# Cross-attention and a mixture of experts: batch 1's attention products in another order around the router

### What does this kernel compute?

```python
q, k, v = ln(x) @ Wq.T + bq, ctx @ Wk.T + bk, ctx @ Wv.T + bv
attn = softmax(q k / sqrt(8))                   # per head, over 32 rows
x = x + (attn @ v) @ Wo.T + bo
xn = rmsnorm(ln(x)) * norm_scale
vals, idx = top_k(xn @ wg + bg, 4)              # router
gate_full = softmax(vals) spread over 16 experts
h = xn @ w1 + b1                                # per expert, 2 x 128 columns
a, b = minimum(h[..., ::2], 7), clip(h[..., 1::2], -7, 7)
s = a * sigmoid(1.702 * a) * (b + 1)
y = ln(x) + sum_e gate_full[e] * (s @ w2 + b2)  # the ffn has a residual of its own
x = x + y
```

### Which lines change?

On TensorE the shifts 4 to 7 each move up, shift 7 ahead of batch 0's second output product; batch 1's values move ahead of the transposes for the router; one of the three warm-up matmuls there goes; expert 2's even half stands beside its odd half, ahead of the gates. On GpSimd the bias of x is added in three pieces instead of two, the first ahead of the maxima; the second power of batch 0's second norm moves ahead of two small operations on b1. On ScalarE the casts of the first weights are distributed otherwise between the exponentials, and the second half of step 0's clamp moves behind the first Gelu, with step 1's Gelu ahead of two casts.

```diff
-            def add_bias(b):
-                if b:
-                    pool.wait_ge(xl1_made, T)
-                else:
+            def add_bias(i):
+                b, lo, hi = NORM_STEPS[i]
+                if b == 0:
                     pool.wait_ge(xl_made, T)
-                nc.gpsimd.tensor_tensor(x_sb[:, b], x_sb[:, b],
-                                        row_sb[:, 0:D].unsqueeze(1).to_broadcast([P, T, D]),
+                pool.wait_ge(xl1_made, T)
+                nc.gpsimd.tensor_tensor(x_sb[:, b, lo:hi], x_sb[:, b, lo:hi],
+                                        row_sb[:, 0:D].unsqueeze(1).to_broadcast([P, hi - lo, D]),
                                         ALU.add).then_inc(xb_made, 1)
...
             power(2)
+            pool.wait_ge(rows_in, 32)
+            add_bias(0)
             spread_maximum(0)
             spread_maximum(1)
             spread_maximum(2)
             spread_maximum(4)
             spread_maximum(5)
-            pool.wait_ge(rows_in, 32)
-            add_bias(0)
+            add_bias(1)
             spread_maximum(6)
             spread_maximum(7)
...
             power_12(0)
+            power_12(1)
             pool.wait_ge(b1_in, 16)
             nc.gpsimd.tensor_scalar(b1p[:], b1_sb[:, E:2 * E], 1.0, None, ALU.add).then_inc(b1p_made, 1)
             nc.gpsimd.tensor_scalar(lmb[:], b1_sb[:, E:2 * E], -1.0, LIMIT, ALU.mult, ALU.add).then_inc(lmb_made, 1)
-            power_12(1)
             for e in range(4):
                 split(e)
-            add_bias(1)
+            add_bias(2)
...
-            for e in range(3):
+            exponential(4)
+            high_half(0)
+            exponential(5)
+            high_half(1)
+            high_half(2)
+            exponential(6)
+            high_half(3)
+            exponential(7)
+            high_half(4)
+            keep_x1(0)
+            high_half(5)
+            keep_x1(1)
+            for e in range(6, 9):
                 high_half(e)
-            exponential(4)
-            high_half(3)
-            exponential(5)
-            for e in range(4, 7):
-                high_half(e)
-            exponential(6)
-            keep_x1(0)
-            exponential(7)
-            keep_x1(1)
-            high_half(7)
-            high_half(8)
             high_part(0)
-            high_half(9)
             high_part(1)
-            for e in range(10, 14):
+            for e in range(9, 14):
                 high_half(e)
...
-            upper(0)
+            below(0)
             choice(0)
             nc.scalar.preload_act_table(ACT.Gelu_apprx_sigmoid)
             activate(0)
+            above(0)
+            activate(1)
+            gates(0)
             high_half(14)
             high_half(15)
-            gates(0)
-            activate(1)
...
-            for g in SHIFTS[0:G]:
+            for g in SHIFTS[0:G - 1]:
                 denominator(0, g)
             shift(4)
+            denominator(0, SHIFTS[G - 1])
+            shift(5)
             for g in SHIFTS[0:G]:
                 values(0, g)
-            shift(5)
             add_x(0)
+            shift(6)
             add_x(1)
             combine(0)
-            shift(6)
+            shift(7)
             combine(1)
-            shift(7)
             for g in range(G):
                 denominator(1, g)
+            for g in range(G):
+                values(1, g)
             transpose_xn(0)
             pe.wait_ge(x1_kept, 1)
-            warm_up(2, 4)
+            warm_up(1, 4)
             pe.wait_ge(oT_made, 2)
             transpose_xn(1)
             warm_up(1, 4)
...
             up(0)
             up(1)
-            odd_half(2)
-            for g in range(G):
-                values(1, g)
+            up(2)
             spread_gates(0)
             transpose_gates(0)
-            even_half(2)
             up(3)
```

More of the change, by code:

```diff
@@ L498, in residual_1 @@
                 dve.wait_ge(wo_psum, len(NORM_STEPS))
-                dve.wait_ge(xb_made, B)
+                dve.wait_ge(xb_made, len(NORM_STEPS))
                 nc.vector.tensor_tensor(x1[:, 1], WO[1][0][:].rearrange("p (t c) -> p t c", c=D), x_sb[:, 1],
@@ L797, in upper, with below @@
             def upper(n):
-                i = ON_SCALAR.index(n)
+                below(n)
+                above(n)
+            def below(n):
                 act.wait_ge(hb_psum, n + 1)
@@ L804, in upper, with above @@
                                      scale=-1.0).then_inc(below_made, 1)
-                act.wait_ge(below_made, i + 1)
+            def above(n):
+                act.wait_ge(below_made, ON_SCALAR.index(n) + 1)
                 nc.scalar.activation(bt[n % NS][:], bt[n % NS][:], ACT.Relu, bias=two_l[:], scale=-1.0
@@ L958, in add_x @@
                 _, lo, hi = NORM_STEPS[i]
+                pe.wait_ge(xb_made, i + 1)
                 if i == 0:
-                    pe.wait_ge(xb_made, 1)
                     pe.wait_ge(pr_made, G)
```

### What did one profiled run look like?

The page is one execution under the profiler, slowest core; times in us unless marked ns, Lnnn a source line. Parts: engine busy times, 40 slices in busy tenths (PEclk is TensorE's granted clock), DMA queues, the critical chain, the costliest instruction groups (busy, mean ns, idle before and its releaser), DMA issues.

```text
span 111.0 us, 1506 instructions
## 1 busy us (share of the span) xinstructions
PE 105.3 (95%) x431; PEld 65.6 (59%) x431; DVE 90.4 (81%) x216; ACT 56.4 (51%) x106; POOL 37.9 (34%) x55
## 2 busy tenths in 40 slices
PE   5999999799999999999999999999999999999990
PEld 2553433557575766577666746666666666666640
DVE  0597987967999899268999997888977888788871
ACT  4133675957979272995489524227622442223300
POOL 1162999699099719960460000004000000000000
PEclk9999999999999999999999999999999999999999
DMA  2868990000002877504100039895354320000002
GB/s 67 292 172 283 326 337 24 3 6 0 0 0 76 280 278 281 142 15 120 60 0 0 3 70 256 220 299 155 113 187 139 100 86 0 0 0 0 0 0 94
DMA packets 8551, 12.44 MB, mean 112 GB/s; under 512 B 1072, under 2 KB 3904, under 8 KB 8544
## 3 DMA queue, kind: packets, MB, share of 16 engines
q1 hardware_dynamic: 8256, 12.05, 35.8%
q10 hardware_dynamic: 288, 0.32, 0.8%
HBM read 11.77 MB, written 0.59 MB: 111 GB/s over the span
## 4 chain that ended last, share of the span: by engine, by line
PE 92%; ACT 3%; DVE 1%; issue 1%; DVEq 0%; ACTq 0%
PE bank L1101 24%; PE bank L1061 14%; PE bank L1062 14%; PE bank L1065 13%; PE bank L890 5%; PE bank L944 3%; PE bank L935 2%; PE bank L923 2%; PE bank L1053 2%; PE bank L951 2%; PE bank L914 1%; PE bank L904 1%; PE bank L1041 1%; PE bank L973 1%; ACT pr L744 1%; ACT xh L769 1%
## 5 line engine op out<-in xcount | busy, mean ns | idle before, releaser
L794 ACT ACTIVATE ge<-bank,b_sb 128x512 f32<-128x512 f32 x32 | 21.8, 683 | 30.3 <-PE bank L1065 30.3
L1061 PE MATMUL bank<-xh,w1h 128*128 128x512 f32 x64 | 34.8, 544 | 0.0
L1101 PE MATMUL bank<-sg,w_sb 128*128 128x512 f32 x62 | 31.4, 593 | 0.0
L1062 PE MATMUL bank<-xh,w1l 128*128 128x512 f32 x64 | 25.5, 398 | 0.0
L1065 PE MATMUL bank<-xlo,w1h 128*128 128x512 f32 x64 | 25.3, 395 | 0.0
L626 DVE SCALAR_TENSOR_TENSOR sg<-ge,pg 128x512 f32<-128x512 f32 x31 | 22.0, 711 | 1.2 <-ACT ge L794 1.0
L599 DVE TENSOR_SCALAR bt<-bank,b1p 128x512 f32<-128x512 f32 x24 | 18.0, 748 | 5.5 <-PE bank L1065 5.5
L1061 PEld LDWEIGHTS bank<-xh,w1h 128*128 128x128 f32 x64 | 12.1, 189 | 8.4 <-DVE bt L599 3.4
L1062 PEld LDWEIGHTS bank<-xh,w1l 128*128 128x128 f32 x64 | 12.1, 189 | 6.5 <-issue 5.0
L616 DVE SCALAR_TENSOR_TENSOR pg<-bt,gates 128x512 f32<-128x512 f32 x23 | 15.7, 683 | 0.0
L1101 PEld LDWEIGHTS bank<-sg,w_sb 128*128 128x128 f32 x62 | 11.6, 188 | 4.3 <-issue 1.7
(11 more groups left out here) (111 smaller groups left out, 118.9 us busy)
## 6 DMA issues: line engine op xcount, KB each, us to landing
gates<-gate_rows SPq DMA_DIRECT2D x29, 256.0 KB, 4.2
w_sb<-in_w SPq DMA_DIRECT2D x4, 512.0 KB, 6.7
w_sb<-in_w SPq DMA_DIRECT2D x4, 256.0 KB, 7.0
x_sb<-in_x SPq DMA_DIRECT2D x2, 256.0 KB, 3.5
out<-o_sb SPq DMA_DIRECT2D x1, 256.0 KB, 3.5
out<-o_sb SPq DMA_DIRECT2D x2, 128.0 KB, 1.8
cx<-in_ctx ACTq DMA_DIRECT2D x1, 160.0 KB, 3.4
pk<-in_first ACTq DMA_DIRECT2D x1, 148.5 KB, 4.0
```

Source lines behind the costliest of these rows:

```text
L794: nc.scalar.activation(ge[n % NS][:], HA[n % 2][:], ACT.Gelu_apprx_sigmoid, bias=b1_sb[:, n % E:n % E + 1]).then_inc(ge_made, 1)
L1061: nc.tensor.matmul(dst[:], high, xh[:, b], start=True, stop=False)
L1062: nc.tensor.matmul(dst[:], low, xh[:, b], start=False, stop=False)
L1101: nc.tensor.matmul(ACC[b][:], w2_sb[:, e], sg[n % NS][:], start=False, stop=last, skip_group_check=True).then_inc(down_done, 1)
```

### How fast was the old version?

| | |
|---|---|
| time, median of 3 | 112.74 us (112.72 to 113.69) |
| profiled execution | 112.83 us, span 111.0 us |
| PE busy | 105.3 us, 95% of the span |
| DVE busy | 90.4 us, 81% |
| ACT busy | 56.4 us, 51% |
| POOL busy | 37.9 us, 34% |
| chain that ended last, PE | 92% |
| chain that ended last, ACT | 3% |

### Did it help?

The kernel now needs 0.52% more time.

The changed kernel takes 113.64 us (median of 20 runs, 113.22 to 114.24), the kernel before 113.06 us beside it (20 runs, 112.72 to 113.74). The ratio is 1.0052, with a 95% interval of 1.0038 to 1.0066: 0.59 us more.

A forecast was written before the change was run, and what follows sets the result against it. TensorE was taken to bound the kernel where the change acts; a gain of about 0.46 - 0.1, taken as 0.4 us, gave 112.74 - 0.4 = 112.3 us, range 111.6 to 112.9, with 0.84 for within 1%.

The forecast's parts named there:

- 0.7 of the 0.85 us: TensorE ahead of batch 1's denominators: earlier shifts give back about 0.7 of the 0.85 us wait for the last exponential.
- the 0.4 forecast: Whole kernel: gain behind the gates, cut by batch 1's second norm and step 5's Gelu to about 0.46 - 0.1, 0.4 us.
- not 0.1: Router: logits come about 0.1 us later, and the gate with them, after values, earlier shifts and one warm-up less.
- its way to a slower kernel: Shift 4 ahead of batch 0's last denominator delays output products; no wait is won, values push the router 0.76 us: 113.3 us.
- 0.76 us for the values ahead of the router: Slower case, ahead of the router: values cost 0.99 us less 0.23 for a warm-up, which VectorE can't make up.
- its 0.46 us: VectorE, from the gate to 37.55 us: it can win only its 0.46 us wait for batch 1's output product.
- the gate follow the logits alone: Router: the logits come about 0.1 us later, and the gate, at 30.5 us, with them.
- Behind the gates the chain is as forecast: TensorE 0.5 to 0.7 us ahead behind the gates; VectorE, batch 1's second norm and step 5's Gelu limit the gain.

### Why was the prediction wrong?

**The main cause.** The changed kernel is 0.59 us slower because shift 4 was put ahead of batch 0's last denominator. That one line in the kernel before costs 0.8 to 0.9 us (114.10 against 113.30 us, ratio 1.0079); taking it out of the changed kernel gives 112.90 against 113.14 us, 0.9978, 0.25 us faster than the kernel before. By the ratios the two add up: 0.89 - 0.25 = 0.64 us, beside 0.59 us measured, well within their intervals. Everything else in the change is together worth that 0.25 us.

**How one line costs so much.** The shift takes 0.43 us in the chain. And a denominator uses only 32 of TensorE's columns for its weights, and in the traces such matmuls run beside each other: the four products of the values, eight records, took 1.07 us together, and one denominator by itself, two records, 1.05 us. So the last denominator used to start while the third was still running, as soon as its exponential was there (ScalarE made them 0.49 us apart), and the four took 2.00 us. With a matmul of 128 columns between them the first three take 1.51 us, the shift starts only at their end, and the last takes 0.98 us by itself instead of adding 0.49, so 0.49 us of overlap goes: 1.51 + 0.43 + 0.98 = 2.92 us. Neither the last exponential (ready at 16.97 us) nor the shift's own input (16.83 us) was late for the shift's start at 17.57 us. VectorE waits for all four before it inverts, and starts 0.92 us later. The Trainium skill, "TensorEngine Tiling (Array Packing)", section Key Properties, says that tiles of one mode can work at the same time and that a change of the mode drains TensorE; the 2.00 us and the 2.92 us agree.

**What the prediction had wrong first.** It reckoned that the earlier shifts of batch 1 give back 0.7 of the 0.85 us that TensorE idled ahead of batch 1's denominators, and so pay for the values. The idle time did fall, to 0.31 us, but the denominators started 0.13 us later from the scores, not 0.7 earlier: the lost overlap and the later output products had filled the gap with delay. The term that failed is the cost of splitting batch 0's denominators, which the sum took as nothing; it measured 0.92 us at VectorE's inversion and 0.8 to 0.9 us in the time. With the denominators together the gain was there, 0.55 us of the 0.7. Even so the rest of the change brought 0.25 us and not the 0.4 forecast: its gate came 0.32 us late and not 0.1.

**The right number for a wrong reason.** The prediction did name this line, in its way to a slower kernel at 113.3 us, to which it gave no part in the sum and only 0.06 for slower by over 1%. The measured 0.59 us on 112.74 comes to 113.3 too, but that is luck. Shift 4 did delay the output products, so that batch 1's denominators started no earlier; but the price there was 0.76 us for the values ahead of the router (which by itself would make 113.5), and putting the values back won nothing (113.72 us). VectorE did win its 0.46 us back. And the lost overlap, a little more than half of the delay, was not seen.

**What it had wrong second.** It let the gate follow the logits alone: values ahead of the router, logits later, gate later. With the values put back behind the router the logits came 0.55 us earlier, and the gate and the time stayed (113.72 us, 1.0046 beside 1.0052). In the changed kernel the gate hangs on GpSimd as well: VectorE's small subtraction of the largest logit ended 0.03 to 0.04 us behind GpSimd's third bias in six traces, and took anything from 0.30 to 1.02 us for it. With the bias moved behind the gates it took 0.18 us, and the gate came 0.36 us earlier, though still 0.64 us later than in the kernel before, since the logits were late too. GpSimd's line of work starts at the second norm of batch 0, and that waits for the same denominators. So the split reached the gate on two ways at once: against the same kernel with the denominators together it made the logits 0.71 us later, the end of GpSimd's bias 0.68 us, and the gate 0.68 us. Where the values stand made no difference while GpSimd set the gate; with the denominators together it was not tried.

**What it had right.** Behind the gates the chain is as forecast. The change puts the even half of expert 2 ahead of the gates, and TensorE gains by it: it is 1.0 us late at the gate, but starts the first product of the output's bias only 0.11 us late from the scores (25.73 against 25.62). VectorE wins back its 0.46 us of waiting, so batch 1's sum with x is 0.52 us late. The second norm, GpSimd's power and ScalarE's Gelu of step 5 carry that on, and the even half of step 7 idles 0.31 us for that Gelu and starts 0.56 us late. With that Gelu moved ahead of the norm the changed kernel takes 113.01 us beside 113.14 us (0.9981), though its gate is as late; in the kernel before the same edit brings nothing (0.9996). So the delay reached the end nearly all on this way; the moved Gelu and the denominators together in one kernel were not tried.

### What carries over to other kernels?

Here matmuls that use 32 columns overlapped with their neighbours of the same form, so the price of putting a matmul of 128 columns between them was its own 0.43 us and 0.49 us of lost overlap. Take such a price from the length of the whole group and from that of one member by itself, not from the matmul that is put in. What a group's last member releases matters more than how full the engine looks: here TensorE was busy on either side of the line, and VectorE's and GpSimd's work behind it was late. When a fast engine's small operation has a duration that differs from run to run, compare its end with that of the engine beside it before taking it for the work itself.

### What did the runs show of the hardware?

VectorE's `td` subtraction, whose inputs both lie in SBUF, took 0.18 us with GpSimd idle and 0.30, 0.32, 0.45, 0.49, 0.56 and 1.02 us beside GpSimd's bias, each time ending 0.03 to 0.04 us behind it. In the one other trace with this bias, the kernel before with the moved Gelu, it started only 0.12 us ahead of the bias's end, took 0.17 us and ended 0.05 us behind: there was nothing left to stretch. The addition `lgb`, one of whose inputs lies in PSUM, took 0.22 to 0.23 us whether GpSimd worked or not. A product of 512 columns with both inputs in SBUF took 1.29 us beside the moved bias and 0.69 us without it. The Trainium skill, "SBUF — State Buffer", section Who interferes with whom, says that a VectorE instruction with two SBUF inputs contends with a GpSimd instruction that reads SBUF, and that the port pair they share is an exclusive lock; the six ends agree. It does not make every pair slow: in the changed kernel the product at 35.01 us took 0.69 us beside GpSimd's power of 128x4 elements (34.49 to 35.52 us). The power for the second norm of batch 0, the splits and the bias on GpSimd are therefore part of the router's time, though no wait in the program ties the subtraction to the bias.
